# Second normalisation of a vision block: means from a ninth router column, sums of squares from ScalarE

### What does this kernel compute?

```python
def _layernorm(x, axis=-1, eps=1e-05):
    m = jnp.mean(x, axis=axis, keepdims=True)
    v = jnp.var(x, axis=axis, keepdims=True)
    return (x - m) / jnp.sqrt(v + eps)

h = tok(x)                            # patches @ W.T + b, class token, positions
h = h + attn(_layernorm(h))           # first normalisation
h = h + ffn(_layernorm(h))            # second normalisation
# ffn: logits = xn @ w_router + b_router; top 2 of 8 experts, at most cap rows each;
#      per expert gelu(buf @ w1 + b1) @ w2 + b2; weighted back into the rows
```

### What does the change do?

`wr_c` gets a ninth column of 1/256, so that the router products also give each row's mean. VectorE no longer takes statistics in the second normalisation: it copies the nine columns to SBUF (`means2`). ScalarE then squares `mean - h` over each tile's row with a summing accumulator (`sum_squares`), once per tile, and takes the root of the sum over 256 plus eps. `rstd2` reads mean and products from the copy. `rstd2` A is moved behind `sums` C in VectorE's list; the other steps keep their places.

```diff
+READ = NE + 1
-        wr_c = sb("wr_c", [128, KD, NE])
+        wr_c = sb("wr_c", [128, KD, READ])
+        read_s = sb("read_s", [TT, NT, READ])
+        squares = sb("squares", [TT, NT])
...
-                     ("prod", A), ("sums", B_), ("add_up", A), ("rstd1", E), ("prod", B_), ("stats2", A), ("rstd2", A),
-                     ("add_up", B_), ("sums", C), ("stats2", B_), ("sums", E), ("prod", C), ("rstd2", B_), ("prod", E),
-                     ("add_up", C), ("add_up", E), ("choose", 0), ("stats2", C), ("place", 0), ("count", 0),
-                     ("stats2", E), ("rstd2", C), ("rstd2", E), ("choose", 1), ("place", 1), ("count", 1), ("know", 0),
+                     ("prod", A), ("sums", B_), ("add_up", A), ("rstd1", E), ("prod", B_), ("means2", A),
+                     ("add_up", B_), ("sums", C), ("rstd2", A), ("means2", B_), ("sums", E), ("prod", C), ("rstd2", B_), ("prod", E),
+                     ("add_up", C), ("add_up", E), ("choose", 0), ("means2", C), ("place", 0), ("count", 0),
+                     ("means2", E), ("rstd2", C), ("rstd2", E), ("choose", 1), ("place", 1), ("count", 1), ("know", 0),
...
+            pool.memset(wr_c[:, :, NE:], 1.0 / D).then_inc(pool_set, 1)
...
+                else:
+                    sum_squares(g)
+                    for r, a, b in parts:
+                        ins = act.activation(std[0:r, base + a:base + b], squares[0:r, a:b], ACT.Sqrt,
+                                             bias=eps_col[0:r], scale=1.0 / D)
                 ins.then_inc(std_ready, 1)
+
+            def sum_squares(g):
+
+                act.wait_ge(means_read, nth(DVE_ORDER, ("means2",), ("means2", g)))
+                drained(act, "xn_t", g)
+                p = slot("norm2", g)
+                t0, n = GROUPS[g]
+                for i in range(n):
+                    t = t0 + i
+                    r = rows_of(t)
+                    ins = act.activation(xn[0:r, t], p[0:r, i * D:(i + 1) * D], ACT.Square, bias=read_s[0:r, t, NE:],
+                                         scale=-1.0, accum_out=squares[0:r, t:t + 1])
+                ins.then_inc(squared, 1)
+                act.wait_ge(squared, nth(ACT_ORDER, ("root2",), ("root2", g)))
...
+            def means2(g):
+
+                t0, n = GROUPS[g]
+                p = filled(dve, "norm2", g)
+                for r, a, b in tile_parts(t0, t0 + n):
+                    raw = p[0:r, 3 * D + (a - t0) * READ:3 * D + (b - t0) * READ]
+                    ins = dve.tensor_copy(read_s[0:r, a:b], raw.rearrange("p (t e) -> p t e", e=READ))
+                ins.then_inc(means_read, 1)
+                dve.wait_ge(means_read, nth(DVE_ORDER, ("means2",), ("means2", g)))
...
-                        raw = slot("norm2", g)[0:r, 3 * D + (a - GROUPS[g][0]) * NE:3 * D + (b - GROUPS[g][0]) * NE]
-                        dve.tensor_tensor(logit[0:r, a:b], raw.rearrange("p (t e) -> p t e", e=NE),
+                        dve.tensor_tensor(logit[0:r, a:b], read_s[0:r, a:b, 0:NE],
...
+                            pe.wait_ge(pool_set, 8)
                             for k in range(KD):
-                                ins = pe.matmul(p[0:r, 3 * D + i * NE:3 * D + (i + 1) * NE], src[:, k, cols], wr_c[:, k, :],
+                                ins = pe.matmul(p[0:r, 3 * D + i * READ:3 * D + (i + 1) * READ], src[:, k, cols], wr_c[:, k, :],
                                                 start=k == 0, stop=k == KD - 1)
```

More of the change, by code:

```diff
@@ L174, in vit_block @@
         zeros = sb("zeros", [ST, D])
-        bn = sb("bn", [TT, 2 * NT, 6])
-        mv = sb("mv", [TT, 2 * NT, 2])
+        bn = sb("bn", [TT, NT, 6])
+        mv = sb("mv", [TT, NT, 2])
         rstd = sb("rstd", [TT, 2 * NT])
@@ L239, in vit_block @@
         var_ready, std_ready = sem("var_ready"), sem("std_ready")
+        means_read, squared = sem("means_read"), sem("squared")
         stats1_ready, stats2_ready = sem("stats1_ready"), sem("stats2_ready")
@@ L488, in take_roots @@
             def take_roots(kind, g):
[L490 to L494, removed]
-                ins.then_inc(std_ready, 1)
+                base, parts = (0 if kind == "root1" else NT), tile_parts(GROUPS[g][0], sum(GROUPS[g]))
+                if kind == "root1":
+                    act.wait_ge(var_ready, nth(DVE_ORDER, ("stats1",), ("stats1", g)))
+                    for r, a, b in parts:
+                        ins = act.activation(std[0:r, a:b], mv[0:r, a:b, 1], ACT.Sqrt, bias=eps_col[0:r])
+                else:
+                    sum_squares(g)
+                    for r, a, b in parts:
+                        ins = act.activation(std[0:r, base + a:base + b], squares[0:r, a:b], ACT.Sqrt,
+                                             bias=eps_col[0:r], scale=1.0 / D)
+                ins.then_inc(std_ready, 1)
+            def sum_squares(g):
[10 more added lines that the diff above has]
+                act.wait_ge(squared, nth(ACT_ORDER, ("root2",), ("root2", g)))
             def normalise(p, g, base):
@@ L507, in rows2 @@
                 act.wait_ge(stats2_ready, nth(DVE_ORDER, ("rstd2",), ("rstd2", g)))
-                drained(act, "xn_t", g)
                 normalise(slot("norm2", g), g, NT)
@@ L630, in step, with stats1 @@
                 dve.wait_ge(dve_step, steps[0])
-            def stats(kind, g):
-                base, unit = (0, "norm1") if kind == "stats1" else (NT, "norm2")
+            def stats1(g):
                 t0, n = GROUPS[g]
-                p = filled(dve, unit, g)
+                p = filled(dve, "norm1", g)
                 for i in range(n):
                     r = rows_of(t0 + i)
-                    ins = dve.bn_stats(bn[0:r, base + t0 + i], p[0:r, i * D:(i + 1) * D])
+                    ins = dve.bn_stats(bn[0:r, t0 + i], p[0:r, i * D:(i + 1) * D])
                 step(ins)
                 for i in range(n):
-                    ins = dve.bn_aggr(mv[0:rows_of(t0 + i), base + t0 + i], bn[0:rows_of(t0 + i), base + t0 + i])
+                    ins = dve.bn_aggr(mv[0:rows_of(t0 + i), t0 + i], bn[0:rows_of(t0 + i), t0 + i])
                 ins.then_inc(var_ready, 1)
+            def means2(g):
[6 more added lines that the diff above has]
+                dve.wait_ge(means_read, nth(DVE_ORDER, ("means2",), ("means2", g)))
             def spread_rows(kind, g):
@@ L659, in spread_rows @@
                 for r, a, b in parts:
-                    ins = dve.scalar_tensor_tensor(nmr[0:r, base + a:base + b], mv[0:r, base + a:base + b, 0], -1.0,
+                    mean = mv[0:r, a:b, 0] if kind == "rstd1" else read_s[0:r, a:b, NE]
+                    ins = dve.scalar_tensor_tensor(nmr[0:r, base + a:base + b], mean, -1.0,
                                                    rstd[0:r, base + a:base + b], ALU.mult, ALU.mult)
@@ L779, in _ @@
                     for k in range(KD):
-                        dve.tensor_tensor(wr_c[:, k], wr_s[:, k], p[:, 264:264 + NE], ALU.subtract)
+                        dve.tensor_tensor(wr_c[:, k, 0:NE], wr_s[:, k], p[:, 264:264 + NE], ALU.subtract)
                     dve.tensor_copy(bias_o[:, :], p[:, 256:256 + KD]).then_inc(dve_drained, 1)
@@ L791, in _ @@
                     ins.then_inc(dve_drained, 1)
-                elif kind in ("stats1", "stats2"):
-                    stats(kind, n)
+                elif kind == "stats1":
+                    stats1(n)
+                elif kind == "means2":
+                    means2(n)
                 elif kind in ("rstd1", "rstd2"):
```

### What does the profiler show before the change?

How to read it: one execution, slowest core, us unless ns; L and a number is a source line. 1 busy time by engine, 2 the same in 40 slices (tenths; PEclk the granted TensorE clock), 3 DMA queues, 4 the chain that set the end, 5 groups by cost and what they waited for, 6 DMA issues and landing times.

```text
span 171.8 us, 2880 instructions
## 1 busy us (share of the span) xinstructions
PE 158.7 (92%) x1029; PEld 148.6 (87%) x1029; DVE 68.6 (40%) x276; ACT 60.4 (35%) x148; POOL 49.8 (29%) x51
## 2 busy tenths in 40 slices
PE   7899999999999699989899999999999999999910
PEld 7479999986885699889799999999999999999900
DVE  0085873597689995978420301102002020030010
ACT  4116552426445039433035062250521605306010
POOL 2005322044040000004408338074370642406041
PEclk9999999999999858999999999999999999999995
DMA  5999920093031502500488877789767897502213
GB/s 186 409 408 423 382 79 0 20 384 130 4 106 53 159 6 70 161 18 27 95 293 199 300 248 164 224 219 296 241 147 228 235 279 237 83 0 27 23 8 37
DMA packets 17151, 28.37 MB, mean 165 GB/s; under 512 B 1273, under 2 KB 13763, under 8 KB 17013
## 3 DMA queue, kind: packets, MB, share of 16 engines
q1 hardware_dynamic: 14677, 25.38, 43.7%
q0 software_dynamic: 2464, 2.86, 9.7%
HBM read 24.10 MB, written 4.14 MB: 164 GB/s over the span
## 4 chain that ended last, share of the span: by engine, by line
PE 73%; DVE 14%; DMA 6%; issue 2%; POOL 2%; POOLq 1%; SPq 0%; ACT 0%; ACTq 0%; DVEq 0%
PE ps L1128 22%; PE ps L1118 21%; PE ps L1024 6%; PE ps L978 6%; PE ps L1039 4%; DMA first_t<-first 4%; PE ps L959 3%; DVE prod L755 2%; DVE z_s L753 2%; PE ps L1136 2%; DMA rows_in<-xrows,src_row 2%; DVE onehot L730 2%; PE ps L1106 1%; DVE at_p L895 1%; PE ps L943 1%
## 5 line engine op out<-in xcount | busy, mean ns | idle before, releaser
L584 ACT ACTIVATE hid<-ps,b_cur 128x186 f32<-128x186 f32 x64 | 23.1, 412 | 57.9 <-PE ps L1118 57.9
L463 POOL DMA_INDIRECT out_rows<-out_s,dst_row x16 | 23.7, 1483 | 47.8 <-ACT out_s L595 39.4
L868 DVE COPY buf_t<-ps 128x372 f32<-128x372 f32 (+1 forms) x8 | 4.2, 520 | 47.7 <-PE ps L1106 47.6
L448 POOL DMA_INDIRECT rows_in<-xrows,src_row x14 | 13.9, 991 | 32.0 <-DVE src_row L846 28.0
L1118 PE MATMUL ps<-buf_t,w_even 128*128 128x186 f32 x128 | 21.7, 321 | 0.7 <-DVE buf_t L868 0.7
L1128 PE MATMUL ps<-hid,w_even 128*128 128x186 f32 x128 | 21.7, 321 | 0.0
L1118 PE MATMUL ps<-buf_t,patch_t 128*128 128x186 f32 x128 | 21.5, 320 | 0.0
L1128 PE MATMUL ps<-hid,patch_t 128*128 128x186 f32 x128 | 21.5, 321 | 0.0
L1118 PEld LDWEIGHTS ps<-buf_t,w_even 128*128 128x128 f32 x128 | 20.2, 190 | 1.0 <-issue 1.0
L1128 PEld LDWEIGHTS ps<-hid,patch_t 128*128 128x128 f32 x128 | 20.3, 190 | 0.0
L1128 PEld LDWEIGHTS ps<-hid,w_even 128*128 128x128 f32 x128 | 20.3, 190 | 0.0
(11 more groups left out here) (159 smaller groups left out, 223.1 us busy)
## 6 DMA issues: line engine op xcount, KB each, us to landing
w_even<-w SPq DMA_DIRECT2D x8, 1024.0 KB, 5.5
patch_t<-w SPq DMA_DIRECT2D x8, 1024.0 KB, 5.3
patch_t<-patches SPq DMA_DIRECT2D x2, 972.0 KB, 12.0
att<-attn SPq DMA_DIRECT2D x1, 1280.0 KB, 9.2
first_t<-first SPq DMA_DIRECT2D x1, 870.0 KB, 6.8
xrows<-xn SPq DMA_DIRECT2D x3, 288.0 KB, 2.4
out_rows<-h SPq DMA_DIRECT2D x3, 288.0 KB
first_t<-first SPq DMA_DIRECT2D x1, 580.0 KB, 4.1
```

The lines of the kernel that those rows point to most:

```text
L448: pool.indirect_dma_start(out=rows_in[q][0:SIZES[s], s, :], out_offset=None, in_=xrows[:, :], in_offset=bass.IndirectOffsetOnAxis(ap=src_r ...
L463: pool.indirect_dma_start(out=out[:, :], out_offset=bass.IndirectOffsetOnAxis(ap=dst_row[0:SIZES[s], c:c + 1], axis=0), in_=out_s[q][0:SIZ ...
L584: ins = act.activation(hid[:, f, :], bank(pair)[:, (f % 2) * SL:(f % 2 + 1) * SL], ACT.Gelu, bias=b1_cur[q][:, f:f + 1])
```

### How long did it take before?

| | before |
|---|---|
| times of 3 runs, us | 172.84, 174.18, 174.77 |
| profiled execution: time, span | 173.59 us, 171.8 us |
| PE busy | 158.7 us (92%) |
| VectorE (DVE) busy | 68.6 us (40%) |
| ScalarE (ACT) busy | 60.4 us (35%) |
| L639, statistics, 22 tiles of both normalisations | 8.0 us, mean 416 ns |
| L502, normalising, 22 tiles | 10.7 us, mean 557 ns |
| L493, roots, 10 | 2.7 us, mean 294 ns |
| L959, `pick`, 44 matmuls | 9.2 us, mean 374 ns |
| chain that ended last | PE 73%, DVE 14%, DMA 6% |

### What was predicted before the run?

No engine works through; the chain passes between TensorE and VectorE, whose fixed step order decides. 174.18 + 1.7 (delay) - 0.1 (C's statistics) = 175.8 us, with the clock at nothing; range 174.1 to 177.6.

### Did it help?

The edit cost 0.97% of the run time.

| | before | changed |
|---|---|---|
| median of 20 runs, us | 174.18 | 176.13 |
| ratio, 95% interval | | 1.0097 (1.0068 to 1.0126) |
| a second set of runs: median, us | 173.92 | 176.14 |
| its ratio, 95% interval | | 1.0121 (1.0085 to 1.0157) |
| profiled execution: time, span, us | 173.59, 171.8 | 173.96, 172.2 |

By the ratio the change costs 174.18 x 0.0097 = 1.7 us, and 2.1 us in the second set. The ratio leaves out the five runs of the changed kernel that took over 1.5% longer than its fastest, so in the first set it gives less than the 1.95 us between the medians. The first profiled execution of the changed kernel is its fastest run, and the second is nearer to its middle. The document therefore reads both.

A forecast was written before the change was run, and what follows sets the result against it.

The forecast's parts named there:

- a term left at zero: TensorE at half clock from 59.0 to past 65 us; a longer gap may bring this earlier; counted as nothing either way.
- B's root near 54.5 us: ScalarE: A's rows and copy 2.17 us to about 52.6, B's three squares 1.48, root 0.30; `rstd2` B ran at 53.16 before.
- 1.3 us of wait: VectorE stands still for 1.3 us in front of `prod` E, waiting for B's root, and everything behind moves.
- an allowance for reading the accumulator: On ScalarE, an own instruction per square for the read would grow the delay to about 2 us; 1.7 taken.
- 0.1 us back for leaving out C's statistics: VectorE without C's statistics lets `place` 0 start earlier, but `pick(0)` also waits behind TensorE; 0.1 us saved.
- The reason given for the 0.1: `pick(0)` also waits behind TensorE's `norm2` E, which ends at 62.14 us.
- ScalarE's added work: In the second half, squares of C and E lengthen ScalarE's work, but `slots` 1 had 1.1 us to spare behind `pick(0)`.

### Why was the prediction right: the wait was there, the clock was a term left at zero?

**The main cause.** The changed kernel took 176.13 us against 174.18, because two edits meet on ScalarE. VectorE's reciprocal of group A was moved behind the sums of C, so ScalarE could start group A's rows only at 50.26 us; and group B's three squares now stand between those rows and B's root. The root came so late that VectorE stood 1.69 us in front of a short reciprocal, and everything up to the end depends on the steps behind it. With the reciprocal of A put back ahead of the sums, and all squares kept, the wait vanished and the time fell from 176.14 to 173.28 us. So the squares alone cost nothing that shows. With the move alone in the kernel before, without squares, the time was 174.34 us against 173.92 (ratio 1.001, 0.9976 to 1.0045), but at a higher granted clock: against the runs of the kernel before at that clock (173.32 us) it is 1.0 us slower. There VectorE did not wait, but its own list ran 0.65 us late by B's reciprocal. The place of A's reciprocal is thus the cause, and the squares about double what it costs. Most of the loss is the late reciprocal of B; the idle that it brings to TensorE adds time at half clock, as the point on the clock below shows.

**Predicted: B's root near 54.5 us, 1.3 us of wait, raised to 1.7 us by an allowance for reading the accumulator.** The reciprocal of B came 1.78 us late, so the size was right, but that 1.7 met it was luck, as one of its parts was wrong and another was missing. The allowance for the reads was not needed: three squares with their reads went from 52.31 to 53.80 us, 1.49 us, where three plain normalisations take 1.48. Each read is an instruction of its own of 0.2 us, and is hidden in the squares' overlap. What made up most of the difference between 1.3 and 1.78 was not in the sum at all. The last step of A's reciprocal took 0.86 us instead of 0.16, because GpSimd was multiplying at that time (49.31 to 50.21 us; the step ended at 50.23). With GpSimd's product cut to one column the step took 0.16 us, the wait was 0.99 us, and the kernel took 174.79 us.

**Predicted: the clock counted as nothing either way.** This is the step that failed. Runs of the same chip can be sorted by their mean granted clock. Among those at 0.953 to 0.955 the medians are 174.53 us before (9 runs) and 176.35 changed (2 runs); at 0.960 to 0.965 they are 173.98 (9 runs) and 175.90 (6 runs). At like clock the change thus costs 1.8 to 1.9 us, about the 1.78 us by which the reciprocal was late. But the runs' mean clock fell too, from 0.965 to 0.956, and in the kernel before a fall from 0.972 to 0.954 goes with 173.32 to 174.53 us; by that proportion, 0.009 is an estimated 0.6 us. The added idle of TensorE (1.90 us ahead of the last y product) bears on it. With five spare products in that idle and VectorE's wait unchanged at 1.69 us, the mean clock was 0.971 and the time 174.77 us, 1.37 us less. Its nine runs at 0.970 to 0.972 have 174.84 us, against 173.32 before at that clock: 1.5 us, which is what the late reciprocal costs when the clock is not lost. The sum of 1.8 and 0.6 is 2.4 us, against 1.95 us (first set) and 2.2 us (second) between the medians, so one of these parts, both read from medians of few runs, is too large by a few tenths.

What two traces of the changed kernel show fits this. With 3.4 us at half clock between 55 and 72 us (mean 0.90 of full) the execution took 173.96 us, and with 13.6 us at half clock (mean 0.60) 176.38 us, with the same wait of 1.69 us in both. The trace of before has 6.8 us and 173.59 us. A comparison of one trace each would have given 0.4 us, a fifth of the loss. The clock was not all that hid it: the first trace of the changed kernel also ran 0.77 us ahead from the first load on. In the seven traces of this case the products behind the first load start anywhere from 10.80 to 12.01 us. The Trainium skill, in "TensorE: Matmul & The Clock Gate", section "What's actually happening", describes two clock states between which recent activity of TensorE decides. The traces agree: the granted clock showed 1.00 and 0.50, and filling the idle raised its mean. But more idle did not always mean a lower clock here: with the move alone in the kernel before, all ten runs stood at 0.970 to 0.972.

**Predicted: 0.1 us back for leaving out C's statistics.** From the start of TensorE's second normalisation of C to `pick` it was 5.67 us before (62.26 - 56.59), 5.20 in the trace of the changed kernel with little half clock (62.82 - 57.62), and 6.32 in the other (64.05 - 57.73). The saving was 0.5 us at full clock, and lost where TensorE was at 1.2 GHz. The reason given for the 0.1, that `pick` waits behind TensorE's own products, was true only at half clock. In the second half ScalarE's added work did no harm, as predicted: at 68.36 us TensorE went from `pick` to the second `slots` without a gap.

### What carries over to other kernels?

When work moves to another engine, ask what stands in front of it in that engine's list and when the inputs of that come free: here 1.5 us of squares were hidden as soon as one 0.5 us step of VectorE stood where it had been. Count a new idle of TensorE twice, once as the wait and once as what the clock may take behind it, and where the profile shows a stretch at half clock, look at more than one trace before sizing anything. A variant whose runs all stand at another clock than those it is compared with can hide a loss: compare runs of like clock as well. Check in the timeline whether a short VectorE step on SBUF operands will meet a GpSimd instruction.

### What did the runs show of the hardware?

- A VectorE instruction on 111x3 elements with two SBUF operands took 0.86 us when issued 0.06 us after a GpSimd product of 0.90 us, ended 0.02 us after it, and took 0.16 us without it. By these ends it stood still and did not share. The Trainium skill says the same in "SBUF — State Buffer", section "SBUF: two separate sides": the two engines share a pair of ports as an exclusive lock, for VectorE instructions with two SBUF inputs among others. The length of the wait, 0.70 us, is that of this case.
- ScalarE's accumulator costs an instruction of 0.2 us per use (2.3 us busy for 11), but the next activation starts 0.09 us after it does, and a chain of three took no longer than one without reads (1.49 against 1.48 us).
- The changed kernel had 3.4 us at 1.2 GHz in one trace and 13.6 us in another, in the same 17 us stretch. The kernel before has steps in its mean granted clock (0.972, 0.963, 0.954) that go with 173.32, 173.98 and 174.53 us. This is a part of the spread of its runs: those at 0.970 to 0.973 alone range from 172.66 to 174.37 us.
